# Linear attention of a 32-turn stage with full-array matmuls in place of 32-wide tiles

## The chip, the cores and the metric

The kernel runs on one core of a Trainium2 chip. The metric is the device time of one execution in microseconds (us); lower is better. Several executions give a median. One of them is recorded by the hardware profiler, and all durations in this text are from that recording. The engines are PE (TensorE, matmuls; its weight loads are shown apart as PEld), DVE (VectorE), ACT (ScalarE), POOL (GpSimd) and SP (SyncE, which issues transfers). They run side by side and wait for each other through semaphores.

## The reference

The reference is a two-layer network on x of shape 8 x 512 x 256 in float32. Each layer has an attention part and a second part, each behind a layer norm with a modulation. The change concerns only the attention part of layer 1, which has four inner layers (DEPTH = 4) of 8 heads with 32 features. Four of the heads use local attention with a window of 128. The other four use causal linear attention over buckets of 64 tokens:

```python
def causal_linear_attn(q, k, v):
    b, h, n, e = q.shape
    u = n // BUCKET
    q = jax.nn.softmax(q, axis=-1)
    k = jax.nn.elu(k) + 1.0
    bq = q.reshape(b, h, u, BUCKET, e)
    bk = k.reshape(b, h, u, BUCKET, e)
    bv = v.reshape(b, h, u, BUCKET, e)
    k_cum = jnp.cumsum(bk.sum(axis=-2), axis=-2)
    ctx = jnp.einsum('bhund,bhune->bhude', bk, bv)
    ctx = jnp.cumsum(ctx, axis=2)
    ctx = ctx / (k_cum[..., None] + 1e-06)
    ctx = jnp.pad(ctx, ((0, 0), (0, 0), (1, 0), (0, 0), (0, 0)))[:, :, :-1]
    out = jnp.einsum('bhund,bhude->bhune', bq, ctx)
    return out.reshape(b, h, n, e)
...
for i in range(DEPTH):
    x = x + self_attention(layer_norm(x, ln1_g[i], ln1_b[i]), Wq[i], Wk[i], Wv[i], Wo[i], bo[i])
    h = layer_norm(x, ln2_g[i], ln2_b[i])
    x = x + (jax.nn.gelu(h @ W1[i] + b1[i], approximate=False) @ W2[i] + b2[i])
```

With 512 tokens there are 8 buckets. The last is not needed for a context, so 7 contexts of 32 x 32 per head remain, and their sums of k.

## The kernel before

The program is written by hand: each engine has its own list of instructions, and the order of the code is the order of the work. No scheduler moves anything. The function `layer1` runs 32 turns and one more to finish. Turn g works on the attention of batch g % 8 in inner layer g // 8, and beside it on the MLP half of turn g - 1.

On PE a turn runs as follows. `project(g)` (L1338) makes the tokens' q, k, v and the q and k of the local heads by feature. Two transposes of the normalised rows come next (L1334), then `scores` of blocks 0 and 1 (L1355). Eight hidden blocks `hidden(g - 1, m)` follow (L1365), two 512-column matmuls each, and attention work is put between them: `linear_turn` after block 0 (L1373), `scores` of blocks 2 and 3 after block 2, `context` after block 3 (L1379). After block 7 comes `linear_out` (L1389), then the `down` matmuls with the transposes of probabilities between them, then `values` and `out_proj`. Hidden block m waits for the gelu of block m - 2 on ACT (L1307), because both write the same bank of PSUM.

`context` multiplies, for each of 7 buckets u and 4 heads j, k of the head (32 columns) with v of the head and a column of ones (33 columns). A bucket with an odd number takes the whole 128 tokens of its tile, so that it holds the sum of two buckets; one with an even number takes 64 tokens. Each small matmul has its own strip of 32 columns of the array (`tile_position=(0, 32 * j)`). `linear_out` multiplies the normed contexts (32 x 32) with the turned q of the bucket (64 columns), each head in its own 32 x 32 tile on the diagonal of the array.

DVE copies the contexts out of PSUM in `context_sum` (L1175), adds them up over buckets in three steps, adds 1e-6 to the sums of k, takes the reciprocals and multiplies (L1187). That last step signals `ctx_ready`, for which `linear_out` waits. ACT copies the tokens out of PSUM in four pieces (L1290) and v of the linear heads in a fifth (L1291), into a tile that holds the ones. DVE's `masked` (L1163) adds the mask to scores, and `modulate` (L1118) prepares a batch of x in turns 0 to 6 and 26 to 31.

## Time and profile before

| what | value |
|---|---|
| median of 3 executions | 3305.98 us (3303.45 to 3313.31) |
| profiled execution: its time | 3313.31 us |
| profiled execution: span of its instructions | 3311.5 us |
| mean granted TensorE clock over the span | 0.944 of full |
| PE busy | 2937.2 us (89%) |
| DVE busy | 1672.6 us (51%) |
| ACT busy | 1369.5 us (41%) |
| POOL busy | 852.0 us (26%) |
| PE instructions | 20772 records of matmuls |

The span runs from the first instruction to the last. "Busy" is the time in which an engine executes an instruction; waiting does not count. The granted clock is the share of the full TensorE clock of 2.4 GHz that the chip lets through. A row of a timeline has the start, the length from the first start to the last end, the engine, the line, what is written and read, the shapes and the number of records. A float32 matmul leaves two records, a transpose one. The end of a matmul is modelled and lies later than the start of the next, so spacing is read from starts. Brackets at the end of a row say how long the engine stood idle before, and who released it.

### The profile page before, as it was taken

Reading aid. Unit: us, or ns where it says so; the run is one execution under the profiler, and the core shown is the slowest. Engines: PE = TensorE matmul, PEld = TensorE weight load, DVE = VectorE, ACT = ScalarE, POOL = GpSimd, SP = SyncE. Lnnn points to the kernel's source line nnn. Section 1 sums busy time; section 2 is a strip of 40 time slices with the busy share of each in tenths; the row PEclk is TensorE's granted clock in tenths of the full one; section 3 lists DMA queues with packets and bytes.
Section 4 is the critical chain, followed back from the end, with each engine's and each line's share of the span. In section 5 each row is a group of like instructions: output and inputs, shape, how many; then the busy total and the mean of one; then the engine's idle time right before and its main releaser. Section 6 shows DMA issues by size and latency. Waiting matters only on the chain. (4 is left out here: it accounts for less than half of the span.)

```text
span 3311.5 us, 52946 instructions
## 1 busy us (share of the span) xinstructions
PE 2937.2 (89%) x20772; PEld 1997.9 (60%) x20772; DVE 1672.6 (51%) x5025; ACT 1369.5 (41%) x2997; POOL 852.0 (26%) x830
## 2 busy tenths in 40 slices
PE   5889999876999999999999999999998687869993
PEld 2566666653666666666666666666665233668882
DVE  2567776645555544444444444455553677541114
ACT  2666666623444444444444444444433111112222
POOL 1001111123333222222222222233332100115554
PEclk8999999987999999999999999999999899669996
DMA  4000011004000000000000000000000000202325
GB/s 133 16 17 18 18 20 24 5 2 157 8 4 9 17 19 14 1 1 1 15 28 1 1 1 12 31 6 6 11 6 5 10 0 0 89 18 79 75 82 174
DMA packets 65135, 93.94 MB, mean 28 GB/s; under 512 B 9931, under 2 KB 52942, under 8 KB 63848
## 3 DMA queue, kind: packets, MB, share of 16 engines
q1 hardware_dynamic: 57208, 74.24, 7.7%
q0 software_dynamic: 7680, 16.32, 1.9%
q8 instruction: 166, 2.72, 0.3%
q14 instruction: 81, 0.66, 0.1%
HBM read 59.31 MB, written 27.36 MB: 26 GB/s over the span
## 5 line engine op out<-in xcount | busy, mean ns | idle before, releaser
L1369 PE MATMUL bank<-h2T,w 128*128 128x512 f32 x1024 | 473.4, 605 | 16.3 <-ACT h2T L1272 12.7
L1407 PE MATMUL bank<-w,gT 128*128 128x256 f32 x2048 | 465.9, 381 | 0.0
L1407 PEld LDWEIGHTS bank<-w,gT 128*128 128x128 f32 x2048 | 379.3, 190 | 49.7 <-issue 0.5
L1046 POOL TENSOR_TENSOR prob<-prob,rsum 128x512 f32<-128x512 f32 (+1 forms) x256 | 237.8, 949 | 592.8 <-DVE rsum L1193 592.8
L1369 PEld LDWEIGHTS bank<-h2T,w 128*128 128x128 f32 x1024 | 184.6, 191 | 229.3 <-issue 196.8
L1309 ACT ACTIVATE gT<-bank,vec 128x512 f32<-128x512 f32 x256 | 175.3, 687 | 290.6 <-PE bank L1369 290.3
L633 ACT ACTIVATE y<-y,least 128x128 f32<-128x128 f32 (+3 forms) x512 | 251.8, 554 | 50.3 <-DVE least L520 50.3
L520 DVE CUSTOM_DVE_ANT_0 y<-bank,mask 128x128 f32<-128x128 f32 (+3 forms) x512 | 224.0, 486 | 76.8 <-PE bank L726 75.3
L1199 DVE COPY probT<-bank 128x1024 f32<-128x1024 f32 (+1 forms) x128 | 139.2, 1087 | 227.3 <-PE bank L1423 227.3
L1170 DVE CUSTOM_DVE_ANT_0 prob<-bank,mask 128x256 f32<-128x256 f32 (+1 forms) x512 | 164.3, 387 | 169.7 <-PE bank L1361 169.7
L1281 ACT ACTIVATE prob<-prob,least 128x256 f32<-128x256 f32 (+1 forms) x512 | 239.6, 471 | 15.8 <-DVE least L1170 15.4
L742 PE MATMUL bank<-ident,y 128*128 128x128 f32 x1280 | 186.2, 283 | 48.2 <-DVE probT L380 33.4
L1344 PE MATMUL bank<-wtok,hT 128*128 128x512 f32 x512 | 227.3, 597 | 1.0 <-ACT hT L1272 1.0
L742 PEld LDWEIGHTS bank<-ident,y 128*128 128x128 f32 x1280 | 145.3, 144 | 111.6 <-issue 88.4
L1326 ACT COPY aoT<-bank 128x512 f32<-128x512 f32 x32 | 18.8, 587 | 400.5 <-PE bank L1433 400.5
L1290 ACT COPY tok<-bank 128x384 f32<-128x384 f32 x128 | 61.3, 479 | 254.6 <-PE bank L1344 254.6
L1344 PEld LDWEIGHTS bank<-wtok,hT 128*128 128x128 f32 x512 | 98.1, 192 | 111.5 <-issue 109.9
L380 DVE COPY probT<-bank 128x512 f32<-128x512 f32 (+1 forms) x160 | 101.3, 633 | 125.4 <-PE bank L742 125.4
L1102 DVE TENSOR_SCALAR xn<-y,mv,rstd 128x256 f32<-128x256 f32 x256 | 132.9, 580 | 52.6 <-POOL rstd L1027 52.6
L2155 DVE COPY yout<-bank 128x512 f32<-128x512 f32 x40 | 27.7, 692 | 259.8 <-PE bank L2302 259.8
L2290 PE MATMUL bank<-inT,we 128*128 128x256 f32 x640 | 147.8, 385 | 2.4 <-ACT inT L2206 2.4
L2302 PE MATMUL bank<-we,score 128*128 128x256 f32 x640 | 144.6, 379 | 0.0
(287 smaller groups left out, 5088.8 us busy)
## 6 DMA issues: line engine op xcount, KB each, us to landing
w<-in_W SPq DMA_DIRECT2D x8, 1024.0 KB, 5.4
expert_parts<-zeros SPq DMA_DIRECT2D x8, 1024.0 KB, 16.0
we<-in_we SPq DMA_DIRECT2D x16, 512.0 KB, 5.1
rows<-modulation SPq DMA_DIRECT2D x40, 128.0 KB, 2.9
x<-in_x SPq DMA_DIRECT2D x8, 512.0 KB, 9.8
prob<-score SPq DMA_DIRECT2D x64, 64.0 KB, 2.4
probT<-score SPq DMA_DIRECT2D x64, 64.0 KB, 2.4
y<-expert_parts SPq DMA_DIRECT2D x8, 512.0 KB, 8.8
```

Source lines behind the costliest of these rows:

```text
L520: nc.vector.tensor_tensor_reduce(out=prob[:, j, FROM[tile]:FROM[tile] + width], in0=S[:, j, at:at + width], in1=mask[:, T - width:T], scal ...
L633: ins = nc.scalar.activation(one, one, ACT.Exp, bias=least[:, n % 2, tile, j:j + 1], scale=-1.0)
L742: ins = nc.tensor.transpose(H[at % 2][:, col:col + P], prob[:, j0 + j, src:src + P], c.ident[:, :])
L1046: nc.gpsimd.tensor_tensor(two, two, rsum[:, at:at + 2].unsqueeze(2).to_broadcast([P, 2, width]), ALU.mult).then_inc(s["probs"], 1)
L1170: nc.vector.tensor_tensor_reduce(out=prob[:, at, from_col(q):PAIR], in0=S[:, j, off:off + width], in1=mask[:, from_col(q):PAIR], scale=1.0 ...
L1281: nc.scalar.activation(one, one, ACT.Exp, bias=least[:, at:at + 1], scale=-1.0, accum_out=sums[:, at:at + 1]).then_inc(s["exped"], 1)
L1309: nc.scalar.activation(gT[:, m, :], M[m % 2][:, :], ACT.Gelu, bias=v[:, 4 * KD + m:4 * KD + m + 1]).then_inc(s["gelu_done"], 1)
L1344: ins = nc.tensor.matmul(S[:, t, :], hT[:, k, 1 + t * P:1 + (t + 1) * P], wtok[:, k, :], start=(k == 0), stop=(k == KD - 1))
L1369: ins = nc.tensor.matmul(M[m % 2][:, :], w1[:, k, m * P:(m + 1) * P], h2T[:, k, :], start=(k == 0), stop=(k == KD - 1))
L1407: ins = nc.tensor.matmul(M[i][:, (t % 2) * D:(t % 2 + 1) * D], gT[:, m, t * P:(t + 1) * P], w2[:, m, :], start=(m == 0), stop=(m == MF - 1))
L2290: ins = nc.tensor.matmul(UP[(2 * j + i) % 4][:, (m % 2) * CHUNK_T:(m % 2 + 1) * CHUNK_T], w1[e % 2][:, k, m * P:(m + 1) * P], inT[j % 2][: ...
L2302: ins = nc.tensor.matmul(DOWN[j % 2][:, t * D:(t + 1) * D], gT[j % 2][:, k, t * P:(t + 1) * P], w2[e % 2][:, k, :], start=(k == 0), stop=( ...
```

## The change

The v of the linear heads is no longer copied apart: ACT's four token copies take all 512 columns into a wider `tok`, with a column of ones behind them. `context` is one matmul a bucket, all four heads of k (128 columns) against all four of v and the ones (129 columns). That gives the wanted 32 x 32 blocks on the diagonal and products of different heads beside it. Seven results of 129 columns do not fit in one bank, so `context` runs in three chunks (buckets 0 to 2, 3 to 5, and 6) after hidden blocks 1, 4 and 5. On DVE `context_out` multiplies each chunk by `own`, a mask of ones on the diagonal blocks, on its way out of PSUM. The sums and the norming run over 129 and 128 columns instead of 33 and 32 and leave block-diagonal matrices `bd`. `linear_out` is one matmul a bucket with `bd` as weights. POOL builds `own` before the first turn. The semaphore `lin_out` goes, `ctx_out` comes.

```diff
@@ -867,6 +867,10 @@
 
 
 TURNS = DEPTH * B
+VL = 2 * P
+LIN = VL + P
+CTXN = P + 1
+CTXW = P + 4
 PAIR = 2 * P
 
 
@@ -893,16 +897,16 @@
         vec = sb("vec", [P, DEPTH, 8 + MF])
         qT = sb("qT1", [P, T])
         kT = sb("kT1", [P, T])
-        tok = sb("tok", [P, NT, 3 * P])
-        vlin = sb("v_linear", [P, NT, 4, HD1 + 1])
+        tok = sb("tok", [P, NT, LIN + P + 4])
         kneg = sb("kneg", [P, NT, P])
         qmax = sb("qmax", [P, NT, 4])
         qsum = sb("qsum", [P, NT, 4])
         qinv = sb("qinv", [P, NT, 4])
         qlT = sb("qlT", [P, T])
-        ctx = sb("ctx", [P, NU - 1, HD1 + 1])
-        ctxn = sb("ctx_normed", [P, NU - 1, HD1])
+        ctx = sb("ctx", [P, NU - 1, CTXN])
         kcum = sb("kcum", [P, NU - 1])
+        bd = sb("bd", [P, NU - 1, P])
+        own = sb("own", [P, 1, CTXN])
         mask = sb("mask", [P, PAIR])
         least = sb("least1", [P, 16])
         sums = sb("sums1", [P, 16])
@@ -1015,11 +1019,18 @@
             steps = Steps(pool, s["p_steps"])
             nc.gpsimd.memset(zeros[:, :], 0.0).then_inc(s["zeros_ready"], 1)
             nc.gpsimd.memset(aoT[:, 1, 0:BUCKET], 0.0)
-            nc.gpsimd.memset(vlin[:, :, :, HD1:HD1 + 1], 1.0)
+            nc.gpsimd.memset(tok[:, :, LIN + P:LIN + P + 1], 1.0)
+            nc.gpsimd.memset(own[:, :, :], 1.0)
             steps(nc.gpsimd.memset(mask[:, :], 0.0))
             cur = mask[:, P:PAIR]
             nc.gpsimd.affine_select(out=cur, in_=cur, compare_op=ALU.is_ge, fill=BIG, base=0, pattern=[[-1, P]],
-                                    channel_multiplier=1).then_inc(s["masks_ready"], 1)
+                                    channel_multiplier=1)
+            blocks = own[:, 0, 0:P].rearrange("p (h e) -> p h e", e=HD1)
+            steps(nc.gpsimd.affine_select(out=blocks, in_=blocks, compare_op=ALU.is_ge, fill=0.0, base=0,
+                                          pattern=[[-HD1, 4], [0, HD1]], channel_multiplier=1))
+            nc.gpsimd.affine_select(out=blocks, in_=blocks, compare_op=ALU.is_ge, fill=0.0, base=HD1 - 1,
+                                    pattern=[[HD1, 4], [0, HD1]], channel_multiplier=-1)\
+              .then_inc(s["masks_ready"], 1)
 
             def rstd(stats, count, done):
                 pool.wait_ge(s[stats], count)
@@ -1172,20 +1183,25 @@
                                                        scale=1.0, scalar=3e38, op0=ALU.add, op1=ALU.min,
                                                        accum_out=least[:, at:at + 1]).then_inc(s["score_min"], 1)
 
+            def context_out(g, r):
+                dve.wait_ge(s["ctx_full"], 3 * g + r + 1)
+                lo, hi = 3 * r, min(3 * r + 3, NU - 1)
+                src = V[(1, 0, 1)[r]][:, 0:(hi - lo) * CTXW].rearrange("p (u n) -> p u n", n=CTXW)[:, :, 0:CTXN]
+                nc.vector.tensor_tensor(ctx[:, lo:hi, :], src, own[:, :, :].to_broadcast([P, hi - lo, CTXN]),
+                                        ALU.mult).then_inc(s["ctx_out"], 1)
+
             def context_sum(g):
-                dve.wait_ge(s["ctx_full"], g + 1)
-                steps(nc.vector.tensor_copy(ctx[:, :, :],
-                                            V[1][:, 0:(NU - 1) * (HD1 + 1)].rearrange("p (u n) -> p u n", n=HD1 + 1)))
+                dve.wait_ge(s["ctx_out"], 3 * (g + 1))
                 for u in range(2, NU - 1, 2):
                     hi = min(u + 2, NU - 1)
                     steps(nc.vector.tensor_tensor(ctx[:, u:hi, :], ctx[:, u:hi, :],
-                                                  ctx[:, u - 1:u, :].to_broadcast([P, hi - u, HD1 + 1]), ALU.add))
-                steps(nc.vector.tensor_scalar(kcum[:, :], ctx[:, :, HD1], 1e-6, None, ALU.add))
+                                                  ctx[:, u - 1:u, :].to_broadcast([P, hi - u, CTXN]), ALU.add))
+                steps(nc.vector.tensor_scalar(kcum[:, :], ctx[:, :, P], 1e-6, None, ALU.add))
                 steps(nc.vector.reciprocal(kcum[:, :], kcum[:, :]))
                 if g:
                     dve.wait_ge(s["linout_full"], g)
-                nc.vector.tensor_tensor(ctxn[:, :, :], ctx[:, :, 0:HD1],
-                                        kcum[:, :].unsqueeze(2).to_broadcast([P, NU - 1, HD1]), ALU.mult)\
+                nc.vector.tensor_tensor(bd[:, :, :], ctx[:, :, 0:P],
+                                        kcum[:, :].unsqueeze(2).to_broadcast([P, NU - 1, P]), ALU.mult)\
                   .then_inc(s["ctx_ready"], 1)
 
             def invert(g, q):
@@ -1222,11 +1238,14 @@
                         stats_x(B + last)
                     linear_mid(g)
                     masked(g, (0, 1))
+                    context_out(g, 0)
                     masked(g, (2, 3))
                     if g + 1 < B:
                         modulate(g + 1)
                     if last >= 0:
                         modulate(B + last)
+                    context_out(g, 1)
+                    context_out(g, 2)
                     context_sum(g)
                     invert(g, 0)
                     if g + 1 < TURNS:
@@ -1287,9 +1306,7 @@
                 if g < TURNS:
                     for t in range(NT):
                         act.wait_ge(s["tok_full"], 4 * g + t + 1)
-                        nc.scalar.copy(tok[:, t, :], S[:, t, 0:3 * P]).then_inc(s["tok_out"], 1)
-                    nc.scalar.copy(vlin[:, :, :, 0:HD1], S[:, :, 3 * P:4 * P].rearrange("p t (h e) -> p t h e", e=HD1))\
-                      .then_inc(s["lin_out"], 1)
+                        nc.scalar.copy(tok[:, t, 0:LIN + P], S[:, t, :]).then_inc(s["tok_out"], 1)
                     act.wait_ge(s["qk_full"], 2 * g + 1)
                     nc.scalar.mul(qT[:, :], V[0][:, :], -float(HD1) ** -0.5).then_inc(s["qk_out"], 1)
                     act.wait_ge(s["lin_shifted"], 2 * g + 1)
@@ -1376,24 +1393,18 @@
                     ins = nc.tensor.transpose(V[0][:, r * P:(r + 1) * P], tok[:, r, 0:P], c.ident[:, :])
                 ins.then_inc(s["qlT_full"], 1)
 
-            def context(g):
-                for u in range(NU - 1):
+            def context(g, r):
+                for i, u in enumerate(range(3 * r, min(3 * r + 3, NU - 1))):
                     rows = slice(0, BUCKET if u % 2 == 0 else P)
-                    for j in range(4):
-                        ins = nc.tensor.matmul(V[1][32 * j:32 * j + 32, u * (HD1 + 1):(u + 1) * (HD1 + 1)],
-                                               tok[rows, u // 2, P + 32 * j:P + 32 * j + 32],
-                                               vlin[rows, u // 2, j, :],
-                                               start=True, stop=True, tile_position=(0, 32 * j))
+                    ins = nc.tensor.matmul(V[(1, 0, 1)[r]][:, i * CTXW:i * CTXW + CTXN], tok[rows, u // 2, P:2 * P],
+                                           tok[rows, u // 2, LIN:LIN + CTXN], start=True, stop=True)
                 ins.then_inc(s["ctx_full"], 1)
 
             def linear_out(g):
                 pe.wait_ge(s["ctx_ready"], g + 1)
                 for u in range(NU - 1):
                     cols = slice(BUCKET * (u + 1), BUCKET * (u + 2))
-                    for j in range(4):
-                        rows = slice(32 * j, 32 * j + 32)
-                        ins = nc.tensor.matmul(V[0][rows, cols], ctxn[rows, u, :], qlT[rows, cols], start=True,
-                                               stop=True, tile_position=(32 * j, 32 * j))
+                    ins = nc.tensor.matmul(V[0][:, cols], bd[:, u, :], qlT[:, cols], start=True, stop=True)
                 ins.then_inc(s["linout_full"], 1)
 
             def down(g, lo, hi):
...
@@ -1459,7 +1470,7 @@
                     for half in range(KD):
                         turn(half, "turn2_full")
                 if attn:
-                    pe.wait_ge(s["lin_out"], g + 1)
+                    pe.wait_ge(s["tok_out"], 4 * (g + 1))
                     pe.wait_ge(s["qk_out"], 2 * (g + 1))
                     scores(g, (0, 1))
                 if mlp:
@@ -1471,16 +1482,21 @@
                     if attn:
                         if m == 0:
                             linear_turn(g)
+                        if m == 1:
+                            pe.wait_ge(s["lin_k_ready"], g + 1)
+                            context(g, 0)
                         if m == 2:
                             pe.wait_ge(s["score_min"], 16 * g + 8)
                             scores(g, (2, 3))
-                        if m == 3:
-                            pe.wait_ge(s["lin_k_ready"], g + 1)
-                            context(g)
+                        if m == 4:
+                            pe.wait_ge(s["qlT_out"], g + 1)
+                            context(g, 1)
+                        if m == 5:
+                            pe.wait_ge(s["ctx_out"], 3 * g + 1)
+                            context(g, 2)
                 if mlp:
                     pe.wait_ge(s["w2_loaded"], 16 * ((g - 1) // B + 1))
                 if attn:
-                    pe.wait_ge(s["qlT_out"], g + 1)
                     linear_out(g)
                 pieces = NT * MF
                 at = 0
```

The names `tok[:, key, 2 * P + ...]` in `values` become `VL + ...`, the same place.

In PE's list, this is one turn of the steady part before, from hidden block 0 to `down` (a count here is of matmuls; `hidden` is L1369, `linear_turn` L1376, `scores` L1361, `context` L1383, `linear_out` L1395, `down` L1407):

```order
L1369 MATMUL bank<-h2T,w 128x512 x2
L1376 MATMUL bank<-ident,tok 128x128 x4
L1369 MATMUL bank<-h2T,w 128x512 x4
L1361 MATMUL bank<-kT,qT 128x256 x8
L1369 MATMUL bank<-h2T,w 128x512 x2
L1383 MATMUL bank<-v_linear,tok 32x33 x28
L1369 MATMUL bank<-h2T,w 128x512 x8
L1395 MATMUL bank<-qlT,ctx_normed 32x64 x28
L1407 MATMUL bank<-w,gT 128x256 x10
```

And the same piece of the changed kernel (`hidden` is L1386 there, `linear_turn` L1393, `scores` L1378, `context` L1399, `linear_out` L1407, `down` L1418):

```order
L1386 MATMUL bank<-h2T,w1 128x512 x2
L1393 MATMUL bank<-ident,tok 128x128 x4
L1386 MATMUL bank<-h2T,w1 128x512 x2
L1399 MATMUL bank<-tok 128x129 x3
L1386 MATMUL bank<-h2T,w1 128x512 x2
L1378 MATMUL bank<-kT1,qT1 128x256 x8
L1386 MATMUL bank<-h2T,w1 128x512 x4
L1399 MATMUL bank<-tok 128x129 x3
L1386 MATMUL bank<-h2T,w1 128x512 x2
L1399 MATMUL bank<-tok 128x129
L1386 MATMUL bank<-h2T,w1 128x512 x4
L1407 MATMUL bank<-qlT,bd 128x64 x7
```

28 small matmuls in one place became 3, 3 and 1 wide ones in three places, the first of them ahead of `scores`; the last has two hidden blocks between it and `linear_out` where four were.

On DVE, this is what stands before in a row from the last mask to the next layer norm's statistics (`ISA` is the masking instruction):

```order
L1170 ISA prob,least<-bank,mask 128x256
L1170 ISA least 128x1
L1177 COPY ctx<-bank 128x231
L1181 TENSOR_TENSOR ctx<-ctx 128x66 x2
L1181 TENSOR_TENSOR ctx<-ctx 128x33
L1183 TENSOR_SCALAR kcum<-ctx 128x7
L1184 RECIPROCAL kcum<-kcum 128x7
L1187 TENSOR_TENSOR ctx_normed<-ctx,kcum 128x224
L1193 RECIPROCAL rsum<-sums 128x4
L1093 BN_STATS bn<-y 128x6 x4
```

And now (the first `context_out`, of 387 elements a partition, stands eight masks earlier):

```order
L1181 ISA prob,least<-bank,mask 128x256
L1181 ISA least 128x1
L1190 TENSOR_TENSOR ctx<-bank,own 128x387
L1190 TENSOR_TENSOR ctx<-bank,own 128x129
L1197 TENSOR_TENSOR ctx<-ctx 128x258 x2
L1197 TENSOR_TENSOR ctx<-ctx 128x129
L1199 TENSOR_SCALAR kcum<-ctx 128x7
L1200 RECIPROCAL kcum<-kcum 128x7
L1203 TENSOR_TENSOR bd<-ctx,kcum 128x896
L1209 RECIPROCAL rsum<-sums 128x4
L1104 BN_STATS bn<-y 128x6 x4
```

One copy became two multiplications here, and each step of the chain up to the `bd` product is about four times as wide.

## Rows read from the trace of the kernel before

**Rows 1.** who PE waited for, turns 1 to 24: us in total, times, longest

```profile
PE bank L1433 <- DVE probT L1199: 21.1, 24, 0.9
PE bank L1369 <- ACT h2T L1272: 9.1, 24, 0.4
```

**Rows 2.** PE timeline, turns 1, 25, 31: start us, length us, engine, line

```profile
839.61 0.98 PE L1395 MATMUL bank<-qlT,ctx_normed 32*32 32x64 f32 x56
2164.80 0.98 PE L1395 MATMUL bank<-qlT,ctx_normed 32*32 32x64 f32 x56
2503.47 0.98 PE L1395 MATMUL bank<-qlT,ctx_normed 32*32 32x64 f32 x56
```

**Rows 3.** costliest groups of the page, ACT's token copies

```profile
L1290 ACT COPY tok<-bank 128x384 f32<-128x384 f32 x128 | 61.3, 479 | 254.6 <-PE bank L1344 254.6
```

**Rows 4.** timeline of PE, turn 13, context to down

```profile
1493.24 0.59 PE L1369 MATMUL bank<-h2T,w 128*128 128x512 f32 x1
1493.76 1.45 PE L1383 MATMUL bank<-v_linear,tok 64*32 64x33 f32 x56
1495.14 7.13 PE L1369 MATMUL bank<-h2T,w 128*128 128x512 f32 x16
1502.21 0.98 PE L1395 MATMUL bank<-qlT,ctx_normed 32*32 32x64 f32 x56
1503.12 0.48 PE L1407 MATMUL bank<-w,gT 128*128 128x256 f32 x1
```

**Rows 5.** timeline of weight loads (PEld), turn 13, hidden after context

```profile
1495.14 0.30 PEld L1369 LDWEIGHTS bank<-h2T,w 128*128 128x128 f32 x2
1495.68 0.19 PEld L1369 LDWEIGHTS bank<-h2T,w 128*128 128x128 f32 x1 [0.24 <-issue]
1496.11 0.19 PEld L1369 LDWEIGHTS bank<-h2T,w 128*128 128x128 f32 x1 [0.24 <-issue]
```

**Rows 6.** timeline of PE and windows, matmuls of the routing table

```profile
2920.43 27.74 PE L2265 MATMUL bank<-colhot,lohot 128*128 128x80 f32 x128 [10.28 <-DVE colhot L2135]
...
2920.43:2948.17 27.74, 27.74 (x128) 27.52 (x128) 21.39 (x63) 0.00 (x0) 0.00 (x0) 0.50 0.00 1
```

**Rows 7.** groups of PE with shapes apart, context

```profile
L1383 PE MATMUL bank<-v_linear,tok 64*32 64x33 f32 x1024 | 34.0, 204 | 0.0
L1383 PE MATMUL bank<-v_linear,tok 128*32 128x33 f32 x768 | 25.9, 207 | 0.0
```

**Rows 8.** timeline of DVE, end of modulation in turn 5, context_sum in turn 13

```profile
1054.71 1.67 DVE L1128 SCALAR_TENSOR_TENSOR y<-y,rstdx,rows 128x256 f32<-128x256 f32 x4
...
1495.28 0.40 DVE L1177 COPY ctx<-bank 128x231 f32<-128x231 f32 x1 [0.45 <-PE bank L1383]
1495.71 0.72 DVE L1181 TENSOR_TENSOR ctx<-ctx 128x66 f32<-128x66 f32 x3
1496.91 0.39 DVE L1187 TENSOR_TENSOR ctx_normed<-ctx,kcum 128x224 f32<-128x224 f32 x1
```

**Rows 9.** groups of DVE with shapes apart, TENSOR_TENSOR

```profile
L1677 DVE TENSOR_TENSOR pairs_high<-score,xn 128x896 f32<-128x896 f32 x8 | 8.7, 1082 | 0.0
L1677 DVE TENSOR_TENSOR pairs_low<-score,xn 128x256 f32<-128x256 f32 x8 | 3.3, 416 | 0.0
```

**Rows 10.** timeline of PE, turn 29, hidden blocks 1 to 3

```profile
2374.74 1.88 PE L1369 MATMUL bank<-h2T,w 128*128 128x512 f32 x4
2377.23 1.98 PE L1369 MATMUL bank<-h2T,w 128*128 128x512 f32 x4 [0.61 <-ACT gT L1309]
```

**Rows 11.** timeline of DVE and PE, turn 0

```profile
788.40 0.39 DVE L1177 COPY ctx<-bank 128x231 f32<-128x231 f32 x1
...
790.55 1.72 PE L1395 MATMUL bank<-qlT,ctx_normed 32*32 32x64 f32 x56 [6.90 <-DVE ctx_normed L1187]
```

**Rows 12.** timeline of POOL and DVE, opening of layer 1

```profile
749.39 0.29 POOL L1021 TENSOR_SCALAR_AFFINE_SELECT mask<-mask 128x128 f32<-128x128 f32 x1
...
749.71 1.41 DVE L1112 BATCH_NORM_STATS2 bnx<-x 128x6 f32<-128x256 f32 x4 [2.95 <-POOL mask L1021]
```

More of the change, by code:

```diff
@@ L54 @@
-        "score_full score_min exped inverted probs pt_full pt_out av_full ao_out qlT_full qlT_out ctx_full "
-        "ctx_ready linout_full hidden_full gelu_done w2_full w2_added op_full op_added biased_o biased_2 "
-        "misc_full0 misc_full1 misc_out0 misc_out1 fixed_ready fixed_placed heads_placed least0 pt_full0 "
-        "pt_out0 pt_out1 p_steps0 v_steps0 stats0 rstd0 norm0 exped0 scores_full statsf rstdf normf gated0 "
-        "ga_loaded0 ga_loaded1 gb_loaded0 gb_loaded1 stats_x rstd_x modulated rows_loaded0 rows_loaded1").split()
+        "v_chain p_chain lin_shifted lin_exped lin_inverted lin_q_ready lin_k_ready gated products_ready "
@@ new lines @@
+        "scored scores_read expanded weighted reduced cross_shifted cross_exped cross_probs logits_shifted "
+        "logits_exped chosen finished stored expert_weights0 expert_weights1 scattered0 scattered1 scattered2 "
+        "scattered3 gathered0 gathered1 gathered2 gathered3 norm_stats norm_rstd normed_rows rows_stored "
+        "turned_full turned_out logits_full ranks_full hots_ready pairs_used slots_ready moe_const moe_loaded "
+        "in_full in_out up_full up_out down_full down_out base_done landed0 landed1 landed2 landed3 landed4 "
@@ new lines @@
+        "landed5 landed6 scaled summed gated1 cleared vec_loaded proj_loaded wo_loaded bo_loaded w1_loaded "
+        "w2_loaded b2_loaded zeros_ready masks_ready p_steps v_steps stats1 rstd1 norm1 turn1_full h1_gain "
+        "stats2 rstd2 norm2 turn2_full h2_gain tok_full tok_out qk_full qk_out score_full score_min exped "
+        "inverted probs pt_full pt_out av_full ao_out qlT_full qlT_out ctx_full ctx_out ctx_ready linout_full "
[3 rows of a table added]
+        "gb_loaded0 gb_loaded1 stats_x rstd_x modulated rows_loaded0 rows_loaded1").split()
@@ L1433, in values @@
                             ins = nc.tensor.matmul(S[32 * j:32 * j + 32, 0, q * P:(q + 1) * P],
-                                                   tok[:, key, 2 * P + 32 * j:2 * P + 32 * j + 32],
+                                                   tok[:, key, VL + 32 * j:VL + 32 * j + 32],
                                                    probT[:, q, m, j * P:(j + 1) * P],
```

9 lines of the change are left out of this document (removed), and 3 rows, old and new, of the table SEMS.

## The prediction

> **What bounds the kernel now.** I read the page first: TensorE (PE) is busy for 89% of the span, the other engines for half of it or less. The change lies in layer 1, 32 turns g = 0 to 31, so I asked who makes PE wait there. In turns 1 to 24 the longest wait is 21.1 us over 24 turns, for DVE's last copy of turned probabilities, then 9.1 us for ACT's h2T [rows 1]. Neither is touched. Next the period. `linear_out` of turn 1 starts at 839.61, of turn 25 at 2164.80, of turn 31 at 2503.47 us [rows 2]: 24 periods of 55.216 us, then 6 of 56.45. A period that repeats to a few ns while PE idles some 1.3 us in it is PE's own. So every ns added on PE in a turn is paid, and DVE and ACT count only where PE comes to wait for them. ACT's token copies sit idle for 254.6 us on PE's projection before they start [rows 3], so widening them from 384 to 512 columns and dropping the separate v copy is priced at nothing: the projections of q and k, which PE streams meanwhile, are its cover. If DVE's first step on the tokens were bound, the copies would add the difference of one widening, 0.1 us a turn.
>
> **How one matmul is read.** At granted clock 2.4 GHz a 512-column matmul leaves two records, 0.43 us apart (weight loads at 1495.68 and 1496.11 [rows 5]). That is 2 x 512 / 2.4 GHz = 0.427 us: a record is two passes of its columns. Hence 129 columns take 0.109 us a record with some 2 ns between records.
>
> **linear_out.** Before: the 16th record of the hidden block that starts at 1495.14 starts at 1495.14 + 0.54 + 14 x 0.429 = 1501.69 and has streamed at 1502.11. The small matmuls start at 1502.21, the `down` block at 1503.12 [rows 4]. `down` also pays for a weight load that nothing hides: at 1495.14 two loads stand in one group of 0.30 us, of 0.19 each, so the second starts 0.11 later, and the record after comes after 0.54 instead of 0.43 [rows 5]. Before costs 1503.12 - 1502.11 + 0.11 = 1.12 us a turn. After: 7 matmuls, 14 records, 64 columns wide, each behind a load of 128x128 weights. Their stream is 0.053 us, but a load takes 0.107: the second load above, and the 80-column matmuls of the routing table, 128 records in 27.74 us at clock 0.50, (27.74 - 0.42) / 127 = 0.215 us each where 80 columns stream in 0.133 [rows 6]; 0.215 at half clock is 0.107 at full. So 14 x 0.107 = 1.50 us. All operands are full 128 rows, as in the blocks on either side, so nothing else is added. **+0.38 us a turn** (bounds: 14 x 0.059 = 0.83 us if loads hide as in the row-packed groups of now, worked out below, which gives -0.29; 1.70 with one pause and one exposed load on top, +0.58).
>
> **context.** Before: the last hidden record starts 1493.24 and has streamed at 1493.67; first small matmul 1493.76; hidden again 1495.14, plus its exposed load 0.11 [rows 4]: 1.58 us. Inside, 7 buckets take (1495.14 - 1493.76) / 7 = 0.197 us each, though their two 33-column streams are 0.055. `linear_out`, with twice the columns, passes a group in (1503.12 - 1502.21 - 0.09) / 14 = 0.059. The difference is the shape: context alternates between 64-row and 128-row weights (1024 and 768 records [rows 7]), `linear_out` stays at one. At each change of shape the next load waits 0.09 us after the last stream (1493.67 to 1493.76; 1502.11 to 1502.21) and is not hidden. With 32-column weights that makes 0.197 - 0.055 = 0.14 a bucket. With 128-column weights I take 0.09 + 0.107 = 0.20 us a change. The new context keeps the alternation: buckets 0, 2, 4, 6 have 64 rows, 1, 3, 5 have 128. Chunk 0 (64, 128, 64 between hidden blocks of 128) has 4 changes, chunk 1 (128, 64, 128) has 2, chunk 2 (64) has 2: 8 in all. Cost: 14 x 0.109 + 8 x 0.198 = 1.53 + 1.58 = 3.11 us, so **+1.53 us a turn**. No row shows 64x128 weights next to 128x128 ones, so the price of a change has bounds 0 (then -0.05) and 0.20; in between lies the bare 0.09 (+0.67). I take 0.20, by the rows on 64 against 128 rows.
> The Trainium skill speaks against this change in "TensorEngine Tiling (Array Packing)", Key Properties: a change of tiling mode, unlike a change of tile, drains TensorE, and it counts 64x128 as a mode of its own. The trace agrees with a 0.09 us pause at each change of shape; by the rule the 8 changes stay, without it the turn would gain 0.05 us in context.
>
> **DVE, and the new wait.** context_out(0) waits on DVE for chunk 0; queued behind it is masked(2,3), whose scores PE issues after chunk 0 anyway. What can bind is the chain from chunk 2 to `ctx_ready`, for which `linear_out` and all of `down` wait. Let chunk 2's first load be time 0. Its stream ends at 0.107 + 2 x 0.108 = 0.32. PE then has the change back and 8 hidden records: 0.32 + 0.09 + 0.107 + 8 x 0.429 = 3.95. DVE starts some 0.23 after the stream, as now (last bucket streamed 1495.14 - 0.09 = 1495.05, ctx copy 1495.28 [rows 8]), at 0.55. TENSOR_TENSOR takes 416 ns for 256 elements and 1082 for 896, 1.04 ns an element [rows 9]; 129 come to 0.29. Steps: 0.29, then 258, 258 and 129 elements (0.42, 0.42, 0.29), then the two small steps, 0.48 with their gaps (1495.71 + 0.72 to 1496.91 [rows 8]), then 896 elements 1.09, and 0.02 to 0.03 between steps: 3.1 us. ctx_ready at 3.65, first stream 0.15 later at 3.8, under 3.95. So no wait, by 0.15 us; now the margin is some 4.8 us. With modulation ahead of the chain (turns 0 to 6, 26 to 31) DVE is free at 1056.3 now [rows 8], 1.4 later with chunk 0 on PE, and ends context_out(1) 0.55 later, at 1058.3; chunk 2's result comes at 1058.4. The same margin.
>
> **Turns 26 to 31.** There PE waits for the first gelu: hidden starts again at 2377.23 instead of 2374.74 + 1.72 = 2376.46, and pays 0.11 for its load [rows 10]. Chunk 0 (1.44 us) is put into just that gap, so 0.87 us is given back: +1.91 - 0.87 = +1.04.
>
> **Turn 0 and the opening.** Turn 0 has no hidden blocks, PE waited 6.90 us for ctx_normed. DVE began the copy at 788.40, `linear_out` started 790.55 [rows 11]. Chunk 0 pushes scores(2,3) by 0 to 1.4 us, I take 0.8, as PE already waited there. Then 0.55 + 0.29 + 2.8 + 0.14 = 3.8 from 789.2: 793.0, +2.4. `linear_out` itself at half clock takes 14 x 0.215 = 3.0 against the 1.72 of its block: +1.3. Turn 0: +3.6 (ACT copies `linear_out`'s result ahead of the exps of blocks 2 and 3, for which POOL and then PE wait, so I take all as paid). The opening: DVE waits 2.95 us for the mask on POOL, whose affine_select takes 0.29 [rows 12]. Two more of these, one memset and a step wait: +0.9.
>
> **Sum.** 25 x 1.91 = 47.8; 6 x 1.04 = 6.2; turn 0 3.6; opening 0.9: +58.5 us. The profiled execution took 3313.31 us (span 3311.5 and 1.8 around it), so 3371.8. It is 0.2% above the median of the runs, 3305.98; on that median 3364.5. I forecast **3366 us**, 1.8% slower.
>
> **Rivals.**
> 1. *A change of rows costs nothing with 128-column weights.* Then a turn pays +0.33: 25 x 0.33 = 8.3; turns 26 to 31 pay 0.33 - 0.66 (chunk 0 now fills 0.66 of the gap), -2.0; turn 0 and opening +3.8: +10, 3316. For it: no row has the pair. Against: 0.197 us a bucket where 0.06 would do. 5%. With the bare 0.09: 25 x 1.05 + 6 x 0.18 + 4 = +31, 3337: 7%.
> 2. *The DVE chain becomes the bound before linear_out.* For it: margin 0.15 us, and the broadcast operand and a PSUM source over gapped columns are in no row. If the steps take 20% more, the chain is 0.6 longer, 0.45 late in 31 turns: +14, 3380. Against: the copy and the multiply of now lie on the same line as the sizes of [rows 9]. 8%.
> 3. *Faster: 21 instructions fewer twice a turn pay.* Place: `linear_out`, if its 128-column loads hide wholly behind 64 columns (-0.29), and context without price for a change (-0.05): 25 x -0.34 = -8.5, 6 x (-0.34 - 0.66) = -6.0, turn 0 and opening +3.3: -11, 3295. It decides once a record takes under 0.084 us (31 x 14 records at that price bring the sum to nothing). Against: 0.215 at half clock. 3%. The Trainium skill has both sides in "TensorE: Matmul & The Clock Gate": Back-to-back issue gap lets up to 64 columns pass in about 60 cycles, which is this rival; LDWEIGHTS prices a load by its columns, 128 / 1.2 = 107 ns, as measured here.
>
> **Chances.** Forecast 77%, rivals as given. A measurement tells 0.3% from no change. Slower by over 0.3% (above 3316): 0.77 + 0.08 + 0.07 + half of rival 1 = 0.94; same 0.03; faster 0.03. The range reaches from the bare pause (3337) to a chain 0.45 late (3380) with the runs' spread: 3337 to 3382.
>
> **What would show it.** Period of turns 1 to 25 at 57.1 us; context's 14 records in chunks of 1.44, 1.05 and 0.61 us between hidden blocks; a gap near 0.20 us at each change of rows; 64-column records 0.107 apart; no DVE-caused idle before `linear_out`; the gelu wait of turns 26 to 31 gone. A period near 55.5 means rival 1, an idle before the `bd` matmuls in each turn means rival 2, records at 0.06 rival 3. Wrong altogether if PE's clock falls in layer 1.

## The result and the profile after

The changed kernel takes 3364.92 us (3364.76 to 3366.54, 4 runs) against 3306.14 us (3303.45 to 3313.31, 4 runs) of the kernel before. The ratio is 1.0175, with a 95% interval from 1.0157 to 1.0193: slower by 58.8 us, with an interval of some 52 to 64 us. The profiled execution took 3365.23 us, with a span of 3363.5.

The period is read from the starts of `linear_out`, as in [rows 2]. The timeline of PE in the changed kernel, cut at turns 1, 25 and 31 (start and length in us; the window cuts some groups short, so only the starts count):

```profile
837.22 1.45 PE L1407 MATMUL bank<-qlT,bd 128*128 128x64 f32 x12
2210.22 1.67 PE L1407 MATMUL bank<-qlT,bd 128*128 128x64 f32 x14
2556.22 1.00 PE L1407 MATMUL bank<-qlT,bd 128*128 128x64 f32 x8
```

Turns 1 to 25 have a period of (2210.22 - 837.22) / 24 = 57.208 us, where 55.216 stood: **+1.99 us a turn**. Turns 26 to 31 have 57.67 against 56.45: +1.22. PE's list in one steady turn is the piece that answers to [rows 4]:

```profile
1507.30 1.88 PE L1386 MATMUL bank<-h2T,w 128*128 128x512 f32 x4
1509.12 1.32 PE L1399 MATMUL bank<-tok 64*128 64x129 f32 x6
1510.37 1.98 PE L1386 MATMUL bank<-h2T,w 128*128 128x512 f32 x4
1512.28 1.15 PE L1378 MATMUL bank<-kT,qT 32*128 32x256 f32 x16
1513.36 3.70 PE L1386 MATMUL bank<-h2T,w 128*128 128x512 f32 x8
1516.89 1.22 PE L1399 MATMUL bank<-tok 128*128 128x129 f32 x6
1517.95 1.88 PE L1386 MATMUL bank<-h2T,w 128*128 128x512 f32 x4
1519.76 0.49 PE L1399 MATMUL bank<-tok 64*128 64x129 f32 x2
1520.18 3.70 PE L1386 MATMUL bank<-h2T,w 128*128 128x512 f32 x8
1523.71 1.67 PE L1407 MATMUL bank<-qlT,bd 128*128 128x64 f32 x14
1525.22 4.54 PE L1418 MATMUL bank<-w,gT 128*128 128x256 f32 x20
```

`context` is cut into three: 3 matmuls at 1509.12, 3 at 1516.89, 1 at 1519.76. Where its first bucket has 64 rows, the chunk starts late: hidden block 1 (1507.30, 4 records of 0.429) has streamed at 1509.02, the chunk starts 0.10 later. Chunk 1 begins with a 128-row bucket, and there the hidden pair from 1513.36 (0.107 of load and 8 x 0.429) ends at 1516.90: no gap. Its own 1.06 us for 6 records come from the two changes inside. The weight loads of the two chunks show why:

```profile
1509.11 1.13 PEld L1399 LDWEIGHTS bank<-tok 64*128 64x128 f32 x6 [0.76 <-issue]
...
1516.46 0.19 PEld L1399 LDWEIGHTS bank<-tok 128*128 128x128 f32 x1 [0.24 <-issue]
```

The first load of chunk 0 changes the shape and starts at 1509.11, after the hidden block has streamed. The first load of chunk 1 keeps the shape and starts at 1516.46, 0.44 us before the hidden blocks end, so that it is hidden behind them. From 800 to 2500 us the granted clock is 1.00 (2.4 GHz) in both recordings, so the clock has no part in this.

Where the 52.0 us between the two spans came from, worked out from starts in both traces:

| stretch | before | after | difference | forecast |
|---|---|---|---|---|
| layer 0, up to POOL's first memset of layer 1 | 747.05 | 739.72 | -7.3 | 0 |
| from there to linear_out of turn 0 | 43.50 | 46.90 | +3.4 | +3.3 |
| on to linear_out of turn 1 | 49.06 | 50.60 | +1.5 | +2.8 |
| 24 periods, turns 1 to 25 | 1325.19 | 1373.00 | +47.8 | +45.8 |
| 6 periods, turns 25 to 31 | 338.67 | 346.00 | +7.3 | +6.2 |
| from there to the end of the span | 808.03 | 807.28 | -0.8 | +0.4 |

Without the first line, the stretches up to turn 31 sum to +60.1 us, where +58.1 was forecast. The first line is not the change. Layer 0 has the same instructions in both, but the mean granted clock was lower in the recording of before. The windows from 120 to 240 us of before, and then of after (busy us of PE, PEld, DVE, ACT and POOL, then the granted clock, DMA share, GB/s):

```profile
120.00:240.00 120.00, 101.80 (x1072) 71.83 (x1070) 75.31 (x276) 80.06 (x164) 4.42 (x5) 0.94 0.10 18
```

```profile
120.00:240.00 120.00, 98.80 (x1089) 69.39 (x1087) 77.98 (x291) 84.15 (x175) 4.43 (x5) 0.99 0.10 18
```

The mean clock was 0.94 of 2.4 GHz there in one and 0.99 in the other. That fits with the profiled execution of before, 3313.31 us, being the slowest of its four. The forecast on the median was therefore the fair one.

### The profile page after: what moved, and what is told of

Its sections match the earlier page's. It is cut to its first block and busy times, and to the rows that moved or that the text cites. A ratio compares the mean times of both kernels' runs of the same rounds, so it can differ in the third digit from the quotient of the medians.

```text
span 3363.5 us, 47604 instructions
## 1 busy us (share of the span) xinstructions
PE 2992.7 (89%) x18084; PEld 2045.8 (61%) x18084; DVE 1743.7 (52%) x5089; ACT 1367.4 (41%) x2965; POOL 854.1 (25%) x833
## 5 line engine op out<-in xcount | busy, mean ns | idle before, releaser
L1386 PE MATMUL bank<-h2T,w 128*128 128x512 f32 x1024 | 483.9, 606 | 12.6 <-ACT h2T L1291 12.6
L1418 PE MATMUL bank<-w,gT 128*128 128x256 f32 x2048 | 464.4, 380 | 0.0
L1418 PEld LDWEIGHTS bank<-w,gT 128*128 128x128 f32 x2048 | 379.5, 190 | 46.9 <-issue 0.5
L1386 PEld LDWEIGHTS bank<-h2T,w 128*128 128x128 f32 x1024 | 180.1, 190 | 198.9 <-issue 181.1
L1361 PE MATMUL bank<-wtok,hT 128*128 128x512 f32 x512 | 226.9, 596 | 1.0 <-ACT hT L1291 1.0
L1309 ACT COPY tok<-bank 128x512 f32<-128x512 f32 x128 | 75.0, 586 | 243.9 <-PE bank L1361 243.9
L1361 PEld LDWEIGHTS bank<-wtok,hT 128*128 128x128 f32 x512 | 97.9, 191 | 111.2 <-issue 109.6
```

Of the source, the lines that this page charges most:

```text
L1361: ins = nc.tensor.matmul(S[:, t, :], hT[:, k, 1 + t * P:1 + (t + 1) * P], wtok[:, k, :], start=(k == 0), stop=(k == KD - 1))
L1386: ins = nc.tensor.matmul(M[m % 2][:, :], w1[:, k, m * P:(m + 1) * P], h2T[:, k, :], start=(k == 0), stop=(k == KD - 1))
L1418: ins = nc.tensor.matmul(M[i][:, (t % 2) * D:(t % 2 + 1) * D], gT[:, m, t * P:(t + 1) * P], w2[:, m, :], start=(m == 0), stop=(m == MF - 1))
```

## The experiments

The runs are compared by their times where several executions were timed, and by the period, which within one recording repeats to 0.01 us, in all. Layer 0 is the same in all eleven recordings, yet POOL's first memset of layer 1 comes anywhere from 735.50 us (before, regrouped) to 748.45 us (split copies). Executions of the kernel before took from 3298.34 us, at a mean granted clock of 0.949, to 3314.84 us, at 0.943. So a single time is not read to better than some 10 us. A ratio is to executions of the kernel before that were timed beside the run. All periods below are worked out as above, in us:

| kernel | turns 1 to 25 | turns 26 to 31 | time |
|---|---|---|---|
| before | 55.216 | 56.445 | 3306.14 |
| after | 57.208 | 57.666 | 3364.92 |
| all 128 rows | 55.81 | 56.72 | 3325.72 |
| tiled linear_out | 56.754 | 57.213 | 3356.66 |
| chunks regrouped | 56.43 | 56.90 | 3345.96 |
| before, regrouped | 54.543 | 55.772 | 3284.87 |
| longer chain | 57.437 | 57.896 | 3372.64, one execution |
| 32 columns | 57.208 | 57.667 | 3365.24, one execution |
| split copies | 57.204 | 57.560 | 3375.89, one execution |
| before, padded | 54.459 | 55.690 | 3282.91 |
| before, padded and moved | 54.266 | 54.619 | 3270.70 |

The theory was that of the prediction: PE pays 0.20 us at each change of weight shape with 128 columns and 0.107 us for each load in `linear_out`. The rivals were that width or interruption is what costs, and that DVE's chain does.

**All matmuls with 128 rows.** It takes the changes of shape away and leaves widths and interruptions.

```diff
-                    rows = slice(0, BUCKET if u % 2 == 0 else P)
+                    rows = slice(0, P)
```

> The changed kernel with one edit: the even buckets of context take all 128 rows of their tile as well, so every matmul from hidden block 0 to down has 128-row, 128-column weights. Their sums then hold two buckets, so the output is not the reference's. Theory (a change of weight shape costs 0.09 us of pause and 0.107 us of unhidden load, 8 times a turn): the period of turns 1 to 25 falls from 57.21 by 8 x 0.2 = 1.6 to 55.6 us, each chunk is 0.109 us a record, and the time falls by 31 x 1.6 + 0.8 = 50 us to about 3315. Rival (the 129-column matmuls or the three interruptions themselves are what costs, not the shape): period stays within 0.2 of 57.2, time over 3355.

Measured: 3325.72 us (3323.09 to 3328.25), ratio to before 1.0054 (1.0038 to 1.0071). From turn 7 on the period is 55.75, in turns 2 to 6 it is 56.05. The timeline of PE, then of weight loads:

```profile
1501.21 0.83 PE L1399 MATMUL bank<-tok 128*128 128x129 f32 x6
1501.88 1.88 PE L1386 MATMUL bank<-h2T,w 128*128 128x512 f32 x4
1503.60 0.39 PE L1399 MATMUL bank<-tok 128*128 128x129 f32 x2
1503.82 3.60 PE L1386 MATMUL bank<-h2T,w 128*128 128x512 f32 x8
1507.28 1.75 PE L1407 MATMUL bank<-qlT,bd 128*128 128x64 f32 x14
1508.87 3.46 PE L1418 MATMUL bank<-w,gT 128*128 128x256 f32 x15
...
1507.25 1.64 PEld L1407 LDWEIGHTS bank<-qlT,bd 128*128 128x128 f32 x14 [0.66 <-issue]
```

Chunk 1 takes 1501.88 - 1501.21 = 0.67 us for 6 records and chunk 2 0.22 for 2, that is 0.11 a record, and both stand between hidden blocks without a gap. So the three interruptions are free, and width costs only its stream. Of the 59 us, 39 are gone, not 50. In a steady turn 1.46 us are gone where eight changes at 0.195 us (the price found below) make 1.56. The missing 0.10 is in `linear_out`: hidden has streamed at 1503.82 + 8 x 0.429 = 1507.25, and its first load starts only then (1507.25), because bd is ready no sooner. DVE starts on chunk 2's result at 1504.02, 3.23 us before hidden has streamed, where the changed kernel has 3.43: PE no longer pays the 0.20 us of the change back to hidden's shape, so the margin of DVE's chain is used up. Rival 2 shows here as soon as the changes of shape are gone. In turns 2 to 6 modulation stands ahead of the chain and costs another 0.3 us (in turn 4 the first bd matmul comes 0.34 us after hidden has streamed, and the trace names bd for the wait). The same wait is there in turns 26 to 31, and in addition the shorter chunk 0 fills less of the wait for the gelu.

**linear_out undone alone.**

```diff
-                    ins = nc.tensor.matmul(V[0][:, cols], bd[:, u, :], qlT[:, cols], start=True, stop=True)
+                    for j in range(4):
+                        rows = slice(32 * j, 32 * j + 32)
+                        ins = nc.tensor.matmul(V[0][rows, cols], bd[rows, u, rows], qlT[rows, cols], start=True,
+                                               stop=True, tile_position=(32 * j, 32 * j))
```

> The changed kernel with linear_out undone alone: again 28 matmuls of 32x32 tiles, fed with the diagonal blocks of bd. Theory (14 records at 0.112 us and a half-hidden load against 1.12 us for the tiles): the period falls by 0.44 us to 56.77, the time by 31 x 0.44 + 1.3 at half clock in turn 0, at most 15 us, to about 3350. Rival (linear_out is paid by the wait for the DVE chain, which stands 0.1 us behind it): PE would then wait as long for bd and the period stays at 57.2. In the theory's case a second drain comes with the tiles but is already in the 1.12.

Measured: period 56.754, 0.454 less; 3356.66 us (3351.85 to 3359.64), ratio 1.0154 (1.0137 to 1.0171), 8 us less than the changed kernel. The period is as expected to 0.02 us. The median fell by less than the 14 us of the period's sum (31 x 0.454), but its executions spread over 8 us, at mean granted clocks from 0.945 to 0.943. The two recordings compare better: turn 0's `linear_out` starts at 786.62 us in both, and the span is 13.4 us shorter (3350.1 against 3363.5). The 1.3 us at half clock that the theory had for turn 0 did not come back: from there to turn 1 it is 50.69 us, against 50.61 in the changed kernel.

**The chunks regrouped.** Four changes of shape in place of eight, nothing else.

```diff
+CHUNKS_OF = ((0, 2, 4), (1, 3, 5), (6,))
...
-                for i, u in enumerate(range(3 * r, min(3 * r + 3, NU - 1))):
+                for i, u in enumerate(CHUNKS_OF[r]):
```

(DVE's `context_out` writes every second bucket of `ctx` accordingly.)

> The changed kernel with its chunks regrouped: buckets 0, 2, 4 (64 rows), then 1, 3, 5 (128 rows), then 6. Same matmuls, same DVE work, same places; changes of weight shape fall from 8 to 4 a turn. Theory: 4 x 0.2 = 0.8 us less a turn, period 56.4, time down by 25 to about 3340. Rival (alternation is free, the cost is width): no change, over 3360.

Measured: period 56.43, so 0.78 less for 4 changes, **0.195 us each**; 3345.96 us (3340.58 to 3349.69), ratio 1.012 (1.010 to 1.014). The timeline of PE:

```profile
1500.39 0.93 PE L1400 MATMUL bank<-tok 64*128 64x129 f32 x6
1501.25 1.98 PE L1387 MATMUL bank<-h2T,w 128*128 128x512 f32 x4
1507.78 0.83 PE L1400 MATMUL bank<-tok 128*128 128x129 f32 x6
1508.45 1.88 PE L1387 MATMUL bank<-h2T,w 128*128 128x512 f32 x4
```

Chunk 0 (three 64-row buckets) now takes 0.86 us, chunk 1 (three of 128 rows) 0.67 and starts with no gap. This is the cleanest price of a change, since the matmuls, widths and places of the chunks and the number of DVE's elements are the same.

**The kernel before, regrouped.** The same idea at 32 columns.

```diff
-                for u in range(NU - 1):
+                for u in (0, 2, 4, 6, 1, 3, 5):
```

> The kernel before with one edit: context does its 64-row buckets 0, 2, 4, 6 first and then 1, 3, 5, so 5 of the 6 changes between 64x32 and 128x32 weights go. Theory: 5 x 0.14 = 0.7 us less a turn, period 54.5 against 55.22, time down by 32 x 0.7 = 22 us to 3283. Rival (0.197 us a bucket is the price of four small matmuls in a row whatever their rows): no change, 3306.

Measured: period 54.543, 0.673 less for 5 changes, **0.135 us each**; 3284.87 us (3279.0 to 3293.49), ratio 0.9942 (0.9922 to 0.9962). The timeline of PE:

```profile
1474.01 0.78 PE L1383 MATMUL bank<-v_linear,tok 64*32 64x33 f32 x56
1474.72 7.13 PE L1369 MATMUL bank<-h2T,w 128*128 128x512 f32 x16
```

The block takes 0.71 us where [rows 4] had 1.38. A reordering of seven loop steps makes the kernel before faster by 21 us.

**A longer chain on DVE.**

```diff
+                steps(nc.vector.tensor_tensor(pad[:, :], own[:, 0, 0:P], own[:, 0, 0:P], ALU.mult))
                 if g:
                     dve.wait_ge(s["linout_full"], g)
                 nc.vector.tensor_tensor(bd[:, :, :], ctx[:, :, 0:P],
```

> The changed kernel with one idle DVE step of 128 elements (0.28 us and 0.03 of gap) put into context_sum ahead of the bd product. Theory (linear_out's first load may start up to 0.10 us later than it does now, so PE is behind the chain by no more than that): bd is late by 0.31 - 0.10, the period of turns 1 to 25 rises from 57.21 by about 0.2 us to 57.4, and PE shows a wait for bd in nearly every turn. Rival (the chain has slack of half a us or more): period unchanged.

Measured: period 57.437, +0.229. PE does show the delay, though the waits name none for bd: the first load of `linear_out` starts at 1527.18 and is marked as "issue", 0.12 us after bd ends (1525.97 + 1.09 = 1527.06). The timeline of DVE, then of weight loads:

```profile
1525.65 0.29 DVE L1202 TENSOR_TENSOR pad<-own 128x128 f32<-128x128 f32 x1
1525.97 1.09 DVE L1205 TENSOR_TENSOR bd<-ctx,kcum 128x896 f32<-128x896 f32 x1
...
1527.18 1.64 PEld L1409 LDWEIGHTS bank<-qlT,bd 128*128 128x128 f32 x14 [0.79 <-issue]
```

The step put in moved the bd product by 0.32 us (1525.97 - 1525.65), and 0.23 came out in the period: the slack of the changed kernel was 0.09 us, near the 0.10 of the theory. The expectation that PE would show a wait for bd in nearly every turn failed. The hidden blocks start at 1523.52 here and have streamed at 1523.52 + 0.107 + 8 x 0.429 = 1527.06; the first bd matmul starts at 1527.21. Those 0.15 us lie within the modelled end of the record before it and show as no wait, while the 0.34 us of turn 4 in the kernel with all 128 rows did.

**linear_out over 32 of 64 columns.**

```diff
-                    cols = slice(BUCKET * (u + 1), BUCKET * (u + 2))
+                    cols = slice(BUCKET * (u + 1), BUCKET * (u + 1) + 32)
```

> The changed kernel with linear_out over 32 of each bucket's 64 columns; the other half of the linear heads' output is left uncomputed. Theory (a record of these 128x128 weights is bound by its load, 0.107 to 0.112 us, not by its columns): the 14 records stay at 0.112 us and the period at 57.21. Rival (columns bind): the stream halves from 0.053 to 0.027 us, the records come 0.03 to 0.05 us closer and the period falls by 0.4 us or more.

Measured: period 57.208, unchanged to 1 ns. The timeline of PE:

```profile
1524.47 1.64 PE L1407 MATMUL bank<-qlT,bd 128*128 128x32 f32 x14
1525.95 4.35 PE L1418 MATMUL bank<-w,gT 128*128 128x256 f32 x19
```

14 records take some 1.5 us with half the columns. The columns don't bind, the loads do.

**The copies split again.**

```diff
-                        nc.scalar.copy(tok[:, t, 0:LIN + P], S[:, t, :]).then_inc(s["tok_out"], 1)
+                        nc.scalar.copy(tok[:, t, 0:LIN], S[:, t, 0:LIN]).then_inc(s["tok_out"], 1)
+                    nc.scalar.copy(tok[:, :, LIN:LIN + P], S[:, :, LIN:LIN + P]).then_inc(s["lin_out"], 1)
```

> The changed kernel with ACT's copies as they were: four of 384 columns and a fifth for v of the linear heads, which scores waits for. Theory (the widened copies delay DVE's softmax steps by 0.1 us, hidden in turns 1 to 25 but not in 26 to 31, where PE waits for POOL's tok): period of turns 1 to 25 stays 57.21, that of turns 26 to 31 falls by 0.1 from 57.67 to 57.57. Rival (the 0.1 comes from elsewhere, the widening is covered everywhere): both stay.

Measured: 57.204 and 57.560. The widened copies are free in turns 1 to 25 and cost 0.106 us in each of turns 26 to 31. (The single time, 3375.89, is above the changed kernel's for reasons outside the edit: turn 0's `linear_out` starts 8.5 us later, after a layer 0 with a mean granted clock of 0.94 from 120 to 240 us, and the stretch behind turn 31 takes 810.19 us where the changed kernel has 807.28.)

**The kernel before, padded.**

```diff
+            pool.wait_ge(s["masks_ready"], 1)
+            steps(nc.gpsimd.memset(kfirst[BUCKET:P, :, :], 0.0))
...
+                    dve.wait_ge(s["lin_k_ready"], 2 * g + 1)
+                    nc.vector.tensor_copy(kfirst[0:BUCKET, :, :], tok[0:BUCKET, :, P:2 * P]).then_inc(s["lin_k_ready"], 1)
...
-                    rows = slice(0, BUCKET if u % 2 == 0 else P)
+                    k_of = kfirst[:, u // 2, :] if u % 2 == 0 else tok[:, u // 2, P:2 * P]
```

(The copy stands on DVE between masked(0,1) and masked(2,3); PE waits for it in `context`.)

> The kernel before with context's weights all of 128 rows: DVE copies k of the first 64 tokens of each tile into a second tile whose other rows are zero, and even buckets use that. Same result, one DVE copy more, no change of shape inside context. Theory: 6 x 0.135 = 0.81 us less a turn (the price by the regrouped run), period 54.41, time down by 26 us to 3280. Rival (with more rows the small matmuls slow down, or the added DVE copy delays masked(2,3) and PE's scores): period 54.54 or more, no better than the regrouped kernel's 3285.

Measured: period 54.459, 3282.91 us (3281.92 to 3285.47), ratio 0.9921 (0.9904 to 0.9937). The period is 0.76 below before, 0.05 short of what was expected, but 0.08 below the regrouped kernel. Those 0.08 us lie in the `context` block itself, 0.63 us against 0.71, and PE shows no new wait, so the added copy costs PE nothing. They are less than the 0.135 of an average change; why the last one gives less is left open. In the times the two cannot be told apart.

**Padded, and the small matmuls moved together.**

```diff
-                        if m == 2:
+                        if m == 1:
                             pe.wait_ge(s["score_min"], 16 * g + 8)
                             scores(g, (2, 3))
-                        if m == 3:
                             pe.wait_ge(s["lin_k_ready"], 2 * (g + 1))
                             context(g)
```

> The padded kernel with scores of blocks 2 and 3 and context both put behind hidden block 1, next to each other. Theory: one return to 128x128 weights less a turn (0.20 us), so the period of turns 1 to 25 falls from 54.46 to 54.26; in turns 26 to 31 the small matmuls also stand in the wait for the first gelu (0.77 us), so 55.69 falls to about 54.7; with turn 0 the time falls by 25 x 0.2 + 6 x 1.0 = 11 us from the padded kernel's 3283 to 3272. Rival (scores so early wait for DVE's masks of blocks 0 and 1, in turns 26 to 31 above all): PE shows waits for least and the period stays at 54.4 or more.

Measured: **3270.70 us** (3265.98 to 3278.39, 5 runs), ratio to before 0.9888 (0.987 to 0.9907); periods 54.266 and 54.619. The timeline of PE, then PE's longest waits (the window takes in 25 of the waits for probT where [rows 1] has 24):

```profile
1472.12 1.15 PE L1366 MATMUL bank<-kT,qT 32*128 32x256 f32 x16
1473.19 0.27 PE L1388 MATMUL bank<-v_linear,kfirst 128*32 128x33 f32 x8
1473.82 10.57 PE L1374 MATMUL bank<-h2T,w 128*128 128x512 f32 x24
1484.32 0.98 PE L1400 MATMUL bank<-qlT,ctx_normed 32*32 32x64 f32 x56
```

```profile
PE bank L1438 <- DVE probT L1202: 22.0, 25, 0.9
PE bank L1374 <- ACT h2T L1277: 9.1, 24, 0.4
```

`scores`, then `context`, then six hidden blocks in a row. The waits that lead are those of [rows 1], and no wait for a mask has come. One return to 128x128 weights saves 0.193 us; the wait for the gelu in turns 26 to 31 is filled. It is faster than both kernels: 1.1% under the one before, 2.8% under the changed one.

## Why the prediction was right, and where its steps missed

The forecast was 3366 us, measured were 3364.92; the effect was forecast as +58.5 us and came as +58.8. The mechanism that carried the forecast, eight changes of weight shape a turn at 0.2 us each, is shown by the runs. That the totals agree to 0.3 us is luck: the measured effect is known only to some 6 us either way, and the agreement hides errors of both signs in the terms.

**linear_out: +0.38 forecast, +0.45 measured** (tiled run). The load does bind (32-column run). The block takes 1.51 us, as against 1.50 forecast: the first record streams its 0.053 us, and the 13 after it come (1.51 - 0.053) / 13 = 0.112 us apart, not 0.107. The Trainium skill's "TensorE: Matmul & The Clock Gate", LDWEIGHTS, has a load cost its columns, 128 / 1.2 = 107 ns; the trace agrees within 5% in this block. The step that missed is "nothing else is added": the exposed load of the `down` block behind it was booked as saved, but its first 20 records take 4.38 us, against 4.42 in the kernel before with the whole 0.11 exposed, so that some 0.06 us of it is still paid. The bound that went by the row-packed groups fell.

**context: +1.53 forecast, +1.54 measured** (1.99 less 0.45). Read from the starts of the steady turn, from the end of hidden's stream to its restart and with its exposed load of 0.11 where the shape changes back, the three chunks cost 1.46, 1.05 and 0.62 us, 3.13 in all where 3.11 was forecast. The streams of the 14 records, 1.53, are about what the 28 small matmuls cost (1.58), so the changes of shape are the whole of the loss: eight at 0.195 us are 1.56. The price taken was 0.198: a pause of 0.09, read where blocks of 128x128 weights meet 64x32 and 32x32 ones, and a load of 0.107. That 64x128 against 128x128 pays as those do was the guess of the prediction, and the regrouped run shows it: 0.195. The rule of the Trainium skill weighed there, in "TensorEngine Tiling (Array Packing)", Key Properties, is borne out: a change of mode drains TensorE. Of the 0.195 us, 0.09 to 0.10 are the pause (chunk 0 above) and the rest is the load that could not run ahead. With 32-column weights it is 0.135 (before, regrouped).

**The DVE chain: margin 0.15 forecast, 0.09 measured.** The chain's length was right: 3.10 us from the start of context_out(2) to the end of the bd product, forecast and measured.

```profile
1520.29 0.29 DVE L1190 TENSOR_TENSOR ctx<-bank,own 128x129 f32<-128x129 f32 x1 [1.57 <-PE bank L1399]
1520.61 1.22 DVE L1197 TENSOR_TENSOR ctx<-ctx 128x258 f32<-128x258 f32 x3
1522.30 1.09 DVE L1203 TENSOR_TENSOR bd<-ctx,kcum 128x896 f32<-128x896 f32 x1
...
1523.51 1.74 PEld L1407 LDWEIGHTS bank<-qlT,bd 128*128 128x128 f32 x14 [0.46 <-issue]
```

The bd product starts at 1522.30 and ends at 1523.39; `linear_out`'s first load starts at 1523.51, and PE's first matmul follows hidden at 1523.71 without loss. The step that missed is "first stream 0.15 later". From the end of the DVE step to the load that it releases it takes 0.12 us, and the load itself another 0.107: 0.23, not 0.15. Rival 2 stayed away by 0.09 us.

**Turns 26 to 31: +1.04 forecast, +1.22 measured.** Two steps failed. The per-turn cost was 0.08 larger, and the copies' widening was "priced at nothing". The step that failed is the cover named for it: DVE's first step on the tokens starts behind the last copy, 0.1 us later with wide copies, and in these turns DVE goes on from there without a gap, statistics of x included, up to the reciprocals that POOL's product of q waits for. PE's transposes wait for that product. Turn 29, timeline of PE in the changed kernel, then in the kernel before:

```profile
2421.78 1.96 PE L1386 MATMUL bank<-h2T,w 128*128 128x512 f32 x4 [0.38 <-ACT h2T L1291]
2423.98 0.66 PE L1393 MATMUL bank<-ident,tok 128*128 128x128 f32 x4 [0.24 <-POOL tok L1076]
...
2426.28 1.32 PE L1399 MATMUL bank<-tok 64*128 64x129 f32 x6
2427.53 1.98 PE L1386 MATMUL bank<-h2T,w 128*128 128x512 f32 x4
```

```profile
2372.16 1.96 PE L1369 MATMUL bank<-h2T,w 128*128 128x512 f32 x4 [0.38 <-ACT h2T L1272]
2374.25 0.66 PE L1376 MATMUL bank<-ident,tok 128*128 128x128 f32 x4
```

From the start of hidden block 0 to the transposes it is 2.20 us now and was 2.09 before: the wait for tok was there, but shorter. The split-copy run gives 0.106 us back. The wait for the gelu between hidden blocks 1 and 2 is gone as forecast: chunk 0 stands there at 2426.28.

**Opening and turn 0: +4.5 forecast, +3.5 measured** (from POOL's first memset to the transposes at 790.95 below, 51.23 us against 47.75). The opening came as +0.80 (idle 3.75 against 2.95 us in [rows 12]), and turn 0 up to `linear_out` as +2.6 against 2.4. (The prediction's two terms of turn 0, 2.4 and 1.3, make 3.7 and not its 3.6.) The step that missed was that `linear_out`'s 1.3 us at half clock would all be paid. Timeline of DVE, then of PE, in the changed kernel:

```profile
743.18 1.40 DVE L1123 BATCH_NORM_STATS2 bnx<-x 128x6 f32<-128x256 f32 x4 [3.75 <-POOL own L1031]
...
786.62 3.25 PE L1407 MATMUL bank<-qlT,bd 128*128 128x64 f32 x14 [6.82 <-DVE bd L1203]
789.66 1.06 PE L1434 MATMUL bank<-ident,prob 128*128 128x128 f32 x4
790.95 2.07 PE L1434 MATMUL bank<-ident,prob 128*128 128x128 f32 x8 [0.23 <-POOL prob L1057]
```

And PE in the kernel before, at the same transposes as 790.95 above:

```profile
794.80 2.07 PE L1423 MATMUL bank<-ident,prob 128*128 128x128 f32 x8 [1.48 <-POOL prob L1046]
```

PE waited 1.48 us for POOL there, and now 0.23. `linear_out` filled 1.25 us of a wait that ended with POOL anyway. So the stretch to turn 1 came out 1.3 below the sum.

**The base.** The sum was made on an execution whose layer 0 was 7.3 us slow. Carried to the median, it gave 3364.5 us, 0.4 from the measured 3364.92; on the profiled execution it gave 3371.8, where 3365.23 came. The forecast of 3366 lay between the two.

Behind turn 31 the table has -0.8 us where +0.4 was forecast. No experiment was made on it, but the same stretch takes anywhere from 805.65 to 810.19 us in the eleven recordings, so the difference says nothing.

## What to carry to other kernels

Count the changes of the weights' shape (rows or columns of the array in use), not the matmuls: 28 small ones of one shape cost 0.83 us in the padded kernel (0.63 and one change around them), 7 large ones that alternate 3.13. Group matmuls by shape, or pad the short ones with zero rows, before making them wider, and place small blocks next to each other or into a wait. In this kernel a block with few columns cost its weight loads, so widening the weights of `linear_out` from 32 to 128 columns to save instructions lost 0.45 us a turn.
